# New order tables for all engines, and one full-partition copy in place of two in the block inverse of a gated delta-rule kernel

**Trace summary.** How to read it: one execution, slowest core, us unless ns; L and a number is a source line. 1 busy time by engine, 2 the same in 40 slices (tenths; PEclk the granted TensorE clock), 3 DMA queues, 4 the chain that set the end, 5 groups by cost and what they waited for, 6 DMA issues and landing times.

```text
span 791.2 us, 28940 instructions; the slowest of 8 cores (775.2 to 791.2 us)
## 1 busy us (share of the span) xinstructions
PE 716.5 (91%) x12092; PEld 620.9 (78%) x12092; DVE 636.1 (80%) x1669; ACT 615.1 (78%) x1563; POOL 197.3 (25%) x136
## 2 busy tenths in 40 slices
PE   8655899999999999999999999999999998899797
PEld 7644668887888788888888878888888888788587
DVE  4888777988898988898989888888888877753545
ACT  0453888998999899999999979898989888574131
POOL 1004222232332233232323232424141413010100
PEclk9785789999999999999999999999999989886989
DMA  6121322232313040404040403132313120101920
GB/s 183 50 68 20 116 68 57 54 84 52 100 29 110 16 122 17 122 16 122 17 122 17 121 17 101 38 97 47 100 33 106 24 74 9 47 7 44 271 93 7
DMA packets 112082, 55.34 MB, mean 70 GB/s; under 512 B 81712, under 2 KB 105648, under 8 KB 109904
## 3 DMA queue, kind: packets, MB, share of 16 engines
q1 hardware_dynamic: 111952, 53.50, 25.3%
HBM read 49.01 MB, written 4.46 MB: 68 GB/s over the span
## 4 chain that ended last, share of the span: by engine, by line
PE 51%; ACT 20%; DVE 18%; issue 8%; DMA 1%; SPq 1%; POOL 0%; DVEq 0%; ACTq 0%
PE bank L610 11%; PE bank L805 6%; PE bank L620 6%; PE bank L798 6%; DVE cacc L1260 5%; DVE lt L1173 4%; PE bank L774 3%; PE bank L763 3%; ACT xf L1033 2%; ACT xf L1013 2%; PE bank L865 2%; PE bank L690 2%; PE bank L835 2%; ACT xpad L939 2%; ACT km L1005 2%
## 5 line engine op out<-in xcount | busy, mean ns | idle before, releaser
L1298 DVE SCALAR_TENSOR_TENSOR cacc<-xpad,cw,cacc 128x1024 f32<-128x1024 f32 x96 | 127.3, 1326 | 0.2
L1487 POOL TENSOR_TENSOR am<-am,lt 128x1024 f32<-128x1024 f32 x32 | 82.2, 2573 | 120.9 <-DVE lt L1173 87.2
L1363 DVE SCALAR_TENSOR_TENSOR rr<-bank,tab,vp 128x128 f32<-128x128 f32 x224 | 68.4, 344 | 33.4 <-PE bank L805 31.9
L610 PE MATMUL bank<-h_hi,w_hi 128*128 128x512 f32 x192 | 73.7, 468 | 14.6 <-POOL w_lo L1479 10.3
L939 ACT ACTIVATE xpad<-bank 128x512 f32<-128x512 f32 x96 | 58.9, 613 | 29.8 <-PE bank L610 29.1
L960 ACT ACTIVATE am<-bank,sj 128x128 f32<-128x128 f32 x256 | 71.4, 420 | 13.5 <-DVE sj L1280 9.7
L805 PE MATMUL bank<-st,kT 128*128 128x128 f32 x448 | 79.7, 301 | 2.1 <-DVE st L1377 1.9
L798 PE MATMUL bank<-rr,gk 128*128 128x128 f32 x384 | 70.3, 308 | 9.6 <-DVE rr L1363 9.5
L1173 DVE TENSOR_TENSOR_SCAN lt<-lt,cst 128x512 f32<-128x512 f32 x64 | 74.7, 1206 | 0.2 <-DMA lt<-decays 0.2
L798 PEld LDWEIGHTS bank<-rr,gk 128*128 128x128 f32 x384 | 57.0, 201 | 21.0 <-DVE rr L1363 14.9
L1377 DVE SCALAR_TENSOR_TENSOR st<-st,tab,bank 128x128 f32<-128x128 f32 x192 | 58.7, 343 | 17.9 <-PE bank L798 16.5
(11 more groups left out here) (223 smaller groups left out, 1711.9 us busy)
## 6 DMA issues: line engine op xcount, KB each, us to landing
lt<-decays SPq DMA_DIRECT2D x16, 1024.0 KB, 5.1
wq<-in_L_attn_W_qkvz SPq DMA_DIRECT2D x16, 768.0 KB, 5.0
wo<-in_L_attn_W_out SPq DMA_DIRECT2D x16, 256.0 KB, 2.9
diagonal_blocks<-am SPq DMA_DIRECT2D x128, 16.0 KB, 1.7
nt<-diagonal_blocks SPq DMA_DIRECT2D x16, 128.0 KB, 2.0
block_inverses<-xg SPq DMA_DIRECT2D x16, 128.0 KB, 1.7
xd<-block_inverses SPq DMA_DIRECT2D x128, 16.0 KB, 2.1
am<-in_L_ffn_we SPq DMA_DIRECT2D x2, 1024.0 KB, 9.4
```

Of the source, the lines that this page charges most:

```text
L610: last = PE.matmul(b[:, :], w[:, k, col - KCOL:col - KCOL + 128], h[:, k, 512 * q:512 * (q + 1)], start=(i == 0), stop=(i == len(parts) - 1))
L1298: V.scalar_tensor_tensor(out=cacc[1 + h][:, :], in0=xpad[1 + h][:, j:j + T], scalar=taps[:, 2 + h, j:j + 1], in1=cacc[1 + h][:, :], op0=AL ...
L1487: P.tensor_tensor(own, own, decay, ALU.mult).then_inc(am_ready.sem, 1)
```

**Starting point.**

| what | value |
|---|---|
| time, three runs | 797.17 us median (790.13 to 824.38) |
| span of the profiled execution, slowest core | 791.2 us (cores: 775.2 to 791.2) |
| PE busy | 716.5 us, 91% |
| PE weight load busy | 620.9 us, 78% |
| DVE busy | 636.1 us, 80% |
| ACT busy | 615.1 us, 78% |
| POOL busy | 197.3 us, 25% |
| chain that ended last | PE 51%, ACT 20%, DVE 18%, issue 8% |

**Reference program.**

```python
h = _layernorm(x) * (1 + ca) + sa                # x is 1 x 1024 x 256
qkvz = h @ W_qkvz                                # 16 key heads, 32 value heads, 128 wide
conv = silu(sum(xp[:, j:j + Tv, :] * conv_w[:, j] for j in range(4)))
q, k, v = jnp.split(conv, [KDIM, 2 * KDIM], axis=-1)
q = _l2norm(q) * DK ** (-0.5); k = _l2norm(k)
def step(S, inp):                                # for each of the 1024 positions
    q_t, k_t, v_t, a_t, b_t = inp
    S = S * a_t[..., None, None]
    err = jnp.einsum('bhkv,bhk->bhv', S, k_t)
    v_new = (v_t - err) * b_t[..., None]
    S = S + k_t[..., None] * v_new[..., None, :]
    return (S, jnp.einsum('bhkv,bhk->bhv', S, q_t))
x = x + ga * (rmsnorm(o * silu(z)) @ W_out)
x = x + gb * ffn(h2)                             # router, 16 experts of which 4, shared expert
```

**Patch.** It replaces the slots of all five order tables (TensorE, ScalarE, VectorE, GpSimd, SyncE) and changes one part of ScalarE's program. The steady slots move mostly by 0 to 20 hundredths of a pair; those of pairs 0, 1 and 15 more. Of the tables, a choice of entries:

```diff
 PE_SLOTS
-    "gate_rows": (-379.5,), "decays_turned": (-319,), "products_turned": (3,), "k": (47.5, 61),
+    "gate_rows": (-522.2178,), "decays_turned": (-231.4455,), "products_turned": (-1.3582,), "k": (49.1141, 63.0251),
-    "k@0": (-439.5, -306), "v0@0": (-517, -466), "v1@0": (-367, -165),
+    "k@0": (-530.6467, -145.7039), "v0@0": (-531.1467, -530.3967), "v1@0": (-529.3749, -147.2947),
-    "k@1": (-97, -58), "v0@1": (-69.5, -16),
+    "k@1": (-162.8498, -66.5329), "v0@1": (-68.8464, 27.7704),
 ACT_SLOTS
-    "round": (37,), "round@0": (-318,), "round@1": (-96.5,), "vt": (185, 187, 188.5, 203.5), "kt": (218.5, 223, 242, 247),
+    "round": (37.6538,), "round@0": (-336.8321,), "round@1": (-145.5746,), "vt": (179.1218, 189.1122, 193.2551, 202.7632), "kt": (204.0495, 204.9707, 242.3722, 245.3389),
 DVE_SLOTS
-    "tables": (32,), "wl": (159,), "k_conv@0": (-168, -158, -150),
+    "tables": (107.8916,), "wl": (108.432,), "k_conv@0": (-47.6989, -34.1541, -34.1541),
 POOL_SLOTS
-    "split": (198,), "triangle": (273.5, 281.5), "split@0": (-114,), "split@1": (77.5,),
+    "split": (203.7439,), "triangle": (271.1842, 273.1168), "split@0": (-71.2503,), "split@1": (-150.5245,),
 SP_SLOTS
-    "weights": (-3.5,), "decays": (39.5,), "out_weights": (196.5,), "weights@0": (-728.5,),
+    "weights": (7.0741,), "decays": (84.8863,), "out_weights": (301.426,),
...
                 elif name == "y1":
                     b = filled(n, name, j)
-                    for p in (QB, HB + QB):
-                        last = A(yc[p:p + QB, group(j), 0:QB], units(b, 0, p, QB, QB), ACT.Copy, scale=-1.0)
-                    last.then_inc(y1_done.sem, 1)
+                    A(yc[:, group(j), 0:QB], units(b, 0, 0, C, QB), ACT.Copy, scale=-1.0).then_inc(y1_done.sem, 1)
```

More of the change, by code:

```diff
@@ L54 @@
 PE_SLOTS = {
-    "gate_rows": (-379.5,), "decays_turned": (-319,), "products_turned": (3,), "k": (47.5, 61), "v0": (69, 70.5),
[27 rows of a table removed]
+    "gate_rows": (-522.2178,), "decays_turned": (-231.4455,), "products_turned": (-1.3582,), "k": (49.1141, 63.0251),
[40 rows of a table added]
 }
 ACT_SLOTS = {
-    "exps": (-330,), "decay": (-113.5,), "round": (37,), "k": (53, 68.5), "v0": (70.5, 79.5), "k_silu": (94.5,),
[28 rows of a table removed]
+    "exps": (-321.2834,), "decay": (-75.655,), "round": (37.6538,), "k": (52.7168, 66.8246), "v0": (75.4102, 76.1696),
@@ L114 @@
+    "k_silu": (94.0931,), "k_square": (98.2003,), "kk": (108.0412, 109.9264, 116.9521, 121.4399),
[36 rows of a table added]
 }
 DVE_SLOTS = {
[L116 to L119, removed]
[22 rows of a table removed]
+    "gates": (-682,), "residual_gates": (-186.8134,), "softplus": (-289.9626, -240.9626, -192.1339),
@@ new lines @@
+    "beta": (-576.1335,), "products": (-166.6096,), "tables": (107.8916,), "k_conv": (74.3721, 74.5116, 74.5918),
+    "nk": (91.2068, 94.5028, 94.5605), "decays": (80.7735, 82.5411, 85.096, 100.2545), "wl": (108.432,),
+    "v0_conv": (106.0013, 110.948, 121.069), "v1_conv": (137.9163, 140.1536, 164.9133),
+    "q_conv": (140.1095, 141.2212, 155.9044), "kq": (159.0713,), "substitute": (155.9471, 157.5209, 167.6383),
+    "turn": (193.3374, 200.2475), "u0": (218.244, 228.8097), "turn_again": (223.2601, 230.6903),
[33 rows of a table added]
@@ L142 @@
 }
 POOL_SLOTS = {
-    "split": (198,), "triangle": (273.5, 281.5), "roots": (309,), "scale": (519.5,), "split@0": (-114,),
[4 rows of a table removed]
+    "split": (203.7439,), "triangle": (271.1842, 273.1168), "roots": (305.5345,), "scale": (506.5476,),
+    "split@0": (-71.2503,), "triangle@0": (2.4586, 78.5192), "roots@0": (310.6147,), "scale@0": (519.2214,),
+    "split@15": (192.4658,), "triangle@15": (217.0694, 266.9546), "roots@15": (275.3014,), "scale@15": (489.6139,),
+    "split@1": (-150.5245,), "split@14": (186.5229,), "triangle@1": (273.4556, 302.3243),
@@ L149 @@
+    "triangle@14": (212.4383, 277.1302), "roots@1": (305.1875,), "roots@14": (305.7699,), "scale@1": (521.7881,),
+    "scale@14": (511.6078,),
 }
 SP_SLOTS = {
-    "weights": (-3.5,), "decays": (39.5,), "gather": (102,), "blocks_in": (108.5,), "out_weights": (196.5,),
[7 rows of a table removed]
+    "weights": (7.0741,), "decays": (84.8863,), "gather": (109.1836,), "blocks_in": (110.2383,),
+    "out_weights": (301.426,), "blocks_out": (188.1727,), "scatter": (193.085,), "decays@0": (-247.6929,),
+    "gather@0": (-146.3627,), "blocks_in@0": (-134.409,), "out_weights@0": (188.9059,), "blocks_out@0": (189.7303,),
@@ new lines @@
+    "scatter@0": (190.5546,), "weights@15": (11.3018,), "decays@15": (224.3526,), "gather@15": (472.3254,),
+    "blocks_in@15": (473.616,), "out_weights@15": (706.4489,), "blocks_out@15": (489.5866,),
+    "scatter@15": (705.9489,), "weights@14": (-56.2655,), "decays@1": (-152.0835,), "decays@14": (34.1969,),
+    "gather@1": (120.1866,), "gather@14": (111.3106,), "blocks_in@1": (142.5396,), "blocks_in@14": (257.8029,),
+    "out_weights@1": (108.9184,), "out_weights@14": (330.7574,), "blocks_out@1": (201.1803,),
@@ L159 @@
+    "blocks_out@14": (337.1621,), "scatter@1": (205.8865,), "scatter@14": (340.1051,),
 }
```

**Predicted.** The prediction took TensorE to bound the kernel through the sixteen key-head pairs, with room only at the start. Credits of 1.5 + 2 + 6 = 9.5 us from 797.2 gave about 787.5 us, range 774 to 800.

**After the run.** The kernel now needs 4.9% more time.

The kernel after takes 831.72 us (829.62 to 834.10, four runs) beside 795.5 us for the kernel before (four runs): ratio 1.0493, 95% interval 1.0437 to 1.0548. Every ratio in this document, and every time given beside a ratio in the experiments, is of fast runs alone, since in a few slow runs the cores of one die show a lower clock; by its three fast runs the kernel before takes 793.82 us, and of the kernel with the GpSimd multiply in four pieces the profile shown is of a slow run. The change is slower by about 38 us, outside the range of the prediction and on the other side.

The account below looks back on a forecast made before the run.

Parts of the forecast that it names:

- The copy: On ScalarE, two 32-partition copies become one of 128 partitions, saving 11.5 us busy time, mostly slack; credited 1.5 us.
- The steady order: From 120 to 700 us, a perfect order would return about 21 us of TensorE idle time; credited 2 us.
- The start: From 40 to 120 us, TensorE idles 23.3 us; earlier projections, rounding and weights' split were credited 6 us.
- The way to a slower kernel: In-order queues: one moved head waits for a late producer, 1.5 us in 14 steady pairs, adding 21 us: about 818.

**Why the prediction was wrong.**

**The main cause.** The new VectorE order puts a small multiply, the key scaling factors (128x16, two inputs in SBUF), right behind the start of GpSimd's 128x1024 triangle multiply. It is held until GpSimd is done: 1905 ns on average in place of 222. What stands behind it in VectorE's queue starts that much later, and TensorE waits for it. In the steady pair looked at TensorE had two gaps: 1.37 us for the state step right behind the small multiply, and 2.18 us for the next state step, which stood behind a convolution pass (a tap, 128x1024) that had slipped under GpSimd's second triangle multiply and was held too. With the small multiply alone put back to its old slots, all else of the change kept, the kernel took 794.16 us, ratio to before 1.0037, where the whole change has 1.0493. In the old kernel, moving only this instruction under the triangle multiply gave 825.45 us, ratio 1.0392. Taking it out of the new order removes nearly the whole loss, and putting it into the old order brings most of it: that is the cause.

**The mechanism.** In the 24 pairs in which the small multiply was held (13 in the kernel after, 11 in the old kernel with it moved) it ended 0.04 to 0.05 us after GpSimd's multiply, as in the pair looked at (445.76 beside 445.72 us). A tap of the value convolution (128x1024, two SBUF inputs) took 3.15 us in place of 1.28, and where a tap was first GpSimd's multiply took 3.15 us in place of 2.36. Transposes with one SBUF input and steps with a PSUM operand, at 0.43 and 0.6 us, ran under GpSimd's multiply at their usual length. The Trainium skill, page "SBUF — State Buffer", section "Who interferes with whom", says that a VectorE instruction with two SBUF inputs contends with a GpSimd instruction that reads SBUF, that the port pair they share is an exclusive lock, and that issue order decides who blocks. The traces agree, with the numbers above. With the orders kept and GpSimd's multiply cut into four pieces of 128x256, the small multiply fell to 634 ns and the kernel to 800.56 us, ratio 1.0100.

**Why 2 us a pair became 36 us.** Putting the small multiply back returned 1.0493 - 1.0037 = 4.6%, about 36 us, though its extra busy time is only 30.5 - 3.5 = 27.0 us over sixteen pairs. The traces can be divided at one instruction that all kernels share, TensorE's first product with the state in a pair. Medians of the eight cores of the profiled run, us:

| kernel | the third pair's first product, from the start | a pair, from there to the 14th | TensorE idle in such a pair | TensorE busy in such a pair |
|---|---|---|---|---|
| before | 206.6 | 40.9 | 1.9 | 38.9 |
| old order, new copy | 205.7 | 40.6 | 1.8 | 38.7 |
| the whole change | 222.8 | 43.1 | 4.2 | 38.9 |
| the whole change, small multiply put back | 218.8 | 40.0 | 2.4 | 37.6 |
| old order, small multiply moved | 209.4 | 43.9 | 3.5 | 40.5 |

Behind the 14th pair's first product all five need 125 to 127 us. The held multiply makes a pair 43.1 - 40.0 = 3.1 us longer, 34 us over these eleven pairs. Of the 3.1 us, 1.8 are idle time of TensorE. The other 1.3 are busy time: the same matmuls took longer, at a mean granted clock of 0.94 in place of 0.99. After the gaps of 1.37 and 2.18 us a four-microsecond window had 0.50, the 1.2 GHz level, and groups of two 128x512 matmuls took 1.05 us in place of 0.63.

**The copy: direction right, term mis-sized.** The prediction gave it 1.5 us, from the two waits of TensorE that named the copy's line. In the whole change it took 384 ns, and 399 ns with the old order alone, as the neighbouring copy's 396 ns promised. With the old order alone it gave 787.67 us, ratio 0.9932 (0.9893 to 0.9971), about 5.4 us. A wait of TensorE is put down to what ended last alone, so these two waits are not all that the copy can be worth. A steady pair became 0.3 us shorter (40.6 beside 40.9). Why it was worth more is not shown.

**The steady order: the step that failed.** The prediction priced the order by TensorE's idle time, 3.6 us in 100, and credited 2 us of it. That bounds what an order can gain and says nothing of what it can lose. It also took the durations in the profile as fixed properties of the instructions. They are not: the mean of a VectorE tap was 1326 ns before and 1574 after, same shape, and the minimum, median and maximum in the kernel before were already 1260, 1276 and 3146 ns. That spread was the warning. In place of the 2 us gained, the steady pairs lost about 2.2 us each (43.1 beside 40.9). The credit itself was sound apart from the hold: with the small multiply put back a pair takes 40.0 us, 0.6 less than in the old order with the new copy, which is about 6 us over eleven pairs.

**The start: wrong in sign.** The prediction credited 6 us because the weights' split (GpSimd makes the low part of the weights, which TensorE needs) came earlier. TensorE's wait for the split did fall, from 10.3 to 3.9 us. But its wait for the query's silu rose to 11.6 us in one piece (longest before: 3.7) and its longest wait for the squared keys from 5.6 to 9.4 us. With the small multiply put back, the third pair's first product with the state comes at 218.8 us, in the old order with the new copy at 205.7. TensorE idles 5.0 us more before the first pair's first product and 6.6 us more from there to the third pair's (medians of the cores). So the new start costs about 13 us where 6 were credited as a gain. The prediction also misread the tables here. It said that the new ones put both first-value projections and the first second-value projection of pair 0 ahead of its second key half. The old ones did so already (slots -517, -466 and -367, ahead of -306). What is new is that this key half moved back, to -145.7.

**The way to a slower kernel.** The prediction named this very instruction, fetched half a pair earlier, as the strongest risk, but with the wrong mechanism, a wait for a late producer, and at 818 us, with a chance of 0.09 for any loss over 2%. The trace shows no idle time ahead of it, and with nothing changed but GpSimd's multiply in four pieces it took 634 ns. So its inputs were there; the instruction itself was slow.

**What stays open.** With the small multiply put back the ratio is 1.0037, with the old order and the new copy 0.9932: about 8 us of the new order's loss remain. By the table they lie in the start, 13 us later, of which the steady pairs return 6. Which of the moved parts of the first pairs costs them is not shown, as no run put the start back alone. Moving the two held taps clear as well gave 798.07 us, ratio 1.0065; that brought new waits for the state step r, so what the held taps cost is open too.

**What to carry to other kernels.**

In an order of work for several engines, VectorE's instructions with two SBUF inputs and GpSimd's are to be treated as users of one resource: a cheap one ahead of the critical step must not fall just behind the start of a long GpSimd one. Put transposes and PSUM-operand instructions there, which kept their length here, or cut the GpSimd instruction, which brought the ratio from 1.0493 to 1.0100. In a profile, compare median and maximum of an instruction of fixed shape, and where the busy time of an engine grows at the same number of instructions, look at what its neighbour runs at that moment. Time each stage of a kernel between instructions that both versions share: here that showed an order that was better in the steady pairs and worse at the start, which the total time hides.

**What the runs showed of the hardware.**

A multiply of 16 elements a partition, 0.18 us by itself, took a median of 2054 ns in one kernel and 2354 in another, where in most pairs it started 0.26 to 0.34 us after a GpSimd multiply of 128x1024. Holding works both ways: 2.36 us for that GpSimd multiply by itself, 3.12 to 3.18 us when a VectorE tap was first. A gap of 1.93 us on TensorE, within work that kept it busy before, was followed by a window at half the clock (0.50, the 1.2 GHz level), while a gap of 1.32 us in the kernel with the small multiply put back was not: its windows stayed at 1.00, the 2.4 GHz level. A ScalarE copy of 128 partitions by 256 elements took 384 ns, one of 32 partitions by 256 elements 377 ns.
